# Attention over a block cache: old blocks of the odd groups by way of a copy in DRAM

## The chip, the cores and the metric

The kernel runs on one core of one Trainium2 chip. The metric is the device time of one execution in microseconds; of the kernel before there are three runs and one profiled execution. The trace names the engines PE (TensorE; PEld its weight loads), DVE, ACT, POOL (GpSimd) and SP. SP and POOL each have a queue of DMAs of their own (SP's is queue 1, POOL's queue 0); both are served by the core's 16 DMA engines.

## The reference

The input is x of 64 batches of 32 tokens with 256 features, 2048 tokens in all. Four layers are added to it in turn. Two of them matter here:

```
# layer 1: 32 experts of width 96, 4 of them for each token
x = x + experts(adapter(x))
# layer 2: attention over a cache of blocks of 16 positions, then a feed-forward for 1 token in 8
q, k, v = rms/rope(x Wq), rms/rope(x Wk), x Wv          # 8 query heads, 4 key heads of 32
pos     = kv_lens[:, None] + arange(32)
blk     = block_tables[batch, pos // 16]                # a block number from 0 to 513
k_blocks[blk, :, pos % 16, :] = k ; v_blocks[...] = v   # new tokens are written into the cache
k_all, v_all = k_blocks[block_tables], v_blocks[block_tables]
allowed = (kpos <= pos) & (kpos > pos - 128)
o       = softmax(q k_all / 16 where allowed) v_all
```

A batch needs the 11 blocks around its positions: 8 of the window before them and 3 that its 32 tokens can touch. A block holds 16 positions of 256 floats (keys and values of the 4 heads), 16 KB. Block tables are drawn at random, so a block that one batch writes can be read by another: every changed block has to be written before any window is read.

## The kernel before, in words

All engines' programs are written out by hand and meet through semaphores. A group `g` is 4 batches (128 tokens); there are 16 groups. `gather` is an indirect DMA from POOL; its indices are `win_i` (44 rows of the cache for each group, 4 batches by 11 blocks) and `new_i` (for the same 44 rows the row of `newblk` with the changed block, or a number out of bounds, for which nothing is moved). `newblk` in DRAM holds the 192 blocks that this call's tokens change (`SEGS` = 3 x 64).

The order of the work around the change:

- **Block loop of layer 1** (lines 706 to 814). The 8192 pairs of token and expert lie sorted in `sent_d`; they are worked off in `NBK` = 95 blocks of 128. SP loads a block's rows into a ring of 16 (`sp_block`, at most 4 blocks ahead of PE's transposes, 130 KB each). PE transposes them (line 726), multiplies by the expert's weights (736), transposes (746) and multiplies again (754); DVE scales the result into a ring of 4 output buffers (795), and POOL scatters it to `back_d` (`pool_block`, 811). Before DVE writes a buffer of that ring, it waits for the scatter of the block four before (semaphores `gone0` to `gone3`). Between blocks 16 and 17 SP also loads `l2w` and `raw3` (lines 964, 965).
- **Sums, projections and rope.** POOL adds up pairs, PE projects queries, keys and values, POOL scatters new keys and values to `newblk` (1121). In between, POOL starts the gathers of old blocks for groups 0 to 3 (`old_rows`).
- **Attention.** A group takes three steps before PE can use it. `old_rows(g)` gathers its 44 old blocks, one to a partition, 704 KB, into one of four windows (partitions 0 or 64 onward of `early` or `big`). `new_rows(g)` gathers the changed blocks over them. Then the rows are turned: 8 plain DMAs copy them within SBUF into `kv2[g % 6]`, where a partition is one position, with runs of 1 KB. Four of these are issued by SP (line 990 in its loop over `g`, 96 KB each; for group 0 all eight, line 987), four by POOL (`turn_rows`, 1098, 80 KB each). POOL's order in the loop is: `new_rows(g)`, `turn_rows(g - 1)`, `next_rows(g + 2)`, which waits until the window is free and starts the next gather of old blocks.
- PE, DVE and ACT work on batches `n` in a software pipeline: `keys(n)` (2213, where it waits for the group), `scores(n - 1)` (2224), `probs(n - 4)`, `values(n - 5)` (2246).

Semaphores `gold0` to `gold3` count landed old rows, `gone0` to `gone3` changed rows and POOL's turns, `into0` to `into3` SP's turns; `turned`, `got_new` and `turned_later` give the counts to wait for. `yT` is free from the first layer's end until ACT writes the queries into it (`queries_out`, under the name `qT`).

## Time and profile before

| | us |
|---|---|
| runs | 1062.8, 1054.49, 1064.63 (median 1062.8) |
| profiled execution | 1054.8, span on the core 1053.0 |
| block loop of layer 1 | from 259 to 411 |
| attention loop on PE | from 515.7 to 693.7 |
| mean granted clock of TensorE | 0.913 of full speed |

| engine | busy us | share |
|---|---|---|
| PE | 856.5 | 81% |
| PEld | 666.2 | 63% |
| DVE | 568.8 | 54% |
| POOL | 386.4 | 37% |
| ACT | 362.7 | 34% |

Shares are means over very different stages, so the stretches of single stages say more. The DMA engines move 132.24 MB in the span. In the page's chain of work that ended last, PE has 31% and transfers 10%.

### The profile page before, as it was taken

The numbers are of one execution on the slowest core, as the hardware profiler recorded it, in microseconds if no ns is written. First come the engines' busy times: TensorE is split into PE (matmuls) and PEld (weight loads), VectorE is DVE, ScalarE is ACT, GpSimd is POOL, SyncE is SP. The second block draws the span as 40 slices with busy tenths as digits, with TensorE's granted clock in tenths as the row PEclk, the third lists the DMA queues.
The fourth block names the chain that finished last, engine by engine and source line by source line (L and its number), as shares of the span: only waits on it lengthen the run. The fifth ranks groups of instructions, "written<-read, shape, count | busy, mean of one in ns | idle before, by whom it ended". The sixth has DMA issues, their size and how long they took to land.

```text
span 1053.0 us, 17313 instructions
## 1 busy us (share of the span) xinstructions
PE 856.5 (81%) x5173; PEld 666.2 (63%) x5173; DVE 568.8 (54%) x1669; ACT 362.7 (34%) x1001; POOL 386.4 (37%) x411
## 2 busy tenths in 40 slices
PE   2999998813899995785167697998998989999976
PEld 2787786602788884643156576777646657777765
DVE  6647886550677764267046676944353444443322
ACT  3435342321344442122145676831153233222210
POOL 7200726374566665553524343200047003343000
PEclk9999999965999998888578898996998999999998
DMA  9143205578555553861567797600143203332131
GB/s 350 31 171 69 77 17 203 184 244 233 169 144 160 153 151 101 237 204 60 108 146 166 164 174 155 171 2 0 66 146 107 77 10 90 105 96 83 39 100 60
DMA packets 67243, 132.24 MB, mean 126 GB/s; under 512 B 19652, under 2 KB 48733, under 8 KB 64163
## 3 DMA queue, kind: packets, MB, share of 16 engines
q1 hardware_dynamic: 45747, 74.75, 23.6%
q0 software_dynamic: 20960, 54.53, 19.4%
q10 hardware_dynamic: 448, 1.86, 0.5%
q8 instruction: 46, 0.75, 0.3%
q14 instruction: 42, 0.34, 0.1%
HBM read 87.39 MB, written 43.30 MB: 124 GB/s over the span
## 4 chain that ended last, share of the span: by engine, by line
PE 31%; DMA 10%; issue 4%; DVE 3%; ACT 2%; SPq 1%; POOL 1%; DVEq 0%; POOLq 0%; ACTq 0%
PE ps L458 9%; PE ps L736 5%; PE ps L754 3%; DMA early<-newblk,new_i 3%; DMA big<-newblk,new_i 2%; DMA early<-early 2%; PE ps L2403 2%; PE ps L2358 1%; PE ps L2255 1%; PE ps L2297 1%; SPq L987 1%; DMA early<-big 1%; DMA big<-big 1%; PE ps L2359 1%; DMA early<-in_cache,win_i 1%
## 5 line engine op out<-in xcount | busy, mean ns | idle before, releaser
L820 POOL DMA_INDIRECT sent_d<-mid,slot_i x88 | 98.4, 1119 | 114.8 <-DVE mid L619 68.9
L811 POOL DMA_INDIRECT back_d<-early,mid x95 | 94.6, 996 | 58.1 <-issue 43.6
L754 PE MATMUL ps<-early 96*128 (+1 forms) x346 | 97.7, 383 | 0.0
L492 DVE TENSOR_TENSOR hidl<-work,hidh 128x512 fp32r<-128x512 f32 (+1 forms) x56 | 38.8, 692 | 99.3 <-ACT hidh L485 99.3
L765 ACT ACTIVATE early<-ps 128x256 f32<-128x256 f32 x134 | 51.2, 383 | 116.0 <-PE ps L726 115.8
L736 PE MATMUL ps<-big,early 128*128 x380 | 87.7, 354 | 1.5 <-ACT early L765 1.5
L782 DVE TENSOR_TENSOR early<-early,ps 128x96 f32<-128x96 f32 (+1 forms) x134 | 37.2, 278 | 92.7 <-ACT early L770 71.9
L498 ACT ACTIVATE work<-ps 128x512 f32<-128x512 f32 (+1 forms) x56 | 33.4, 596 | 145.5 <-PE ps L458 145.4
L811 POOL DMA_INDIRECT back_d<-big,mid x39 | 38.4, 984 | 110.5 <-DVE big L795 106.3
L726 PE MATMUL ps<-late,mid 128*128 128x128 f32 x268 | 52.7, 279 | 28.4 <-DMA mid<-sent_d,first_i 26.0
L736 PEld LDWEIGHTS ps<-big,early 128*128 128x128 f32 x380 | 60.7, 193 | 10.3 <-issue 4.6
L726 PEld LDWEIGHTS ps<-late,mid 128*128 128x128 f32 x268 | 38.2, 145 | 43.9 <-issue 27.0
L1840 DVE TENSOR_REDUCE early<-ps 128x2 f32<-128x352 f32 x64 | 33.3, 520 | 57.2 <-PE ps L2224 56.5
L770 ACT ACTIVATE early<-ps 128x96 f32<-128x96 f32 (+1 forms) x134 | 36.1, 270 | 75.1 <-PE ps L736 75.1
L754 PEld LDWEIGHTS ps<-early 96*128 96x128 f32 (+1 forms) x346 | 55.4, 191 | 6.3 <-issue 0.7
L458 PE MATMUL ps<-yhigh,l_high 128*128 128x512 f32 x128 | 54.7, 427 | 4.6 <-DVE ylow L1590 3.1
L736 PE MATMUL ps<-early 128*128 x156 | 54.2, 471 | 3.6 <-ACT early L765 3.6
L2224 PE MATMUL ps<-early 128*128 128x176 f32 x256 | 54.8, 342 | 0.0
L1308 ACT ACTIVATE early<-ps,early 128x176 f32<-128x176 f32 x128 | 50.7, 405 | 10.7 <-DVE early L1844 10.0
L485 ACT ACTIVATE hidh<-work 128x512 fp32r<-128x512 f32 (+1 forms) x56 | 35.1, 628 | 53.0 <-DVE work L1611 44.5
L458 PE MATMUL ps<-ylow,l_high 128*128 128x512 f32 x128 | 50.8, 397 | 0.0
L458 PE MATMUL ps<-yhigh,l_low 128*128 128x512 f32 x128 | 50.8, 397 | 0.0
(398 smaller groups left out, 2093.2 us busy)
## 6 DMA issues: line engine op xcount, KB each, us to landing
mid<-sent_d SPq DMA_DIRECT2D x124, 130.0 KB
big<-back_d SPq DMA_DIRECT2D x16, 512.0 KB
early<-back_d SPq DMA_DIRECT2D x16, 256.0 KB, 3.2
early<-in_w SPq DMA_DIRECT2D x3, 1024.0 KB, 12.1
big<-in_gate SPq DMA_DIRECT2D x1, 3072.0 KB, 11.7
big<-in_up SPq DMA_DIRECT2D x1, 3072.0 KB, 11.6
early<-in_gu SPq DMA_DIRECT2D x1, 2816.0 KB, 10.1
sent_d<-work SPq DMA_DIRECT2D x19, 130.0 KB, 4.0
```

Source lines behind the costliest of these rows:

```text
L458: last = nc.tensor.matmul(out, w, x, start=start and n == 0, stop=stop and n == 2)
L492: nc.vector.tensor_tensor(low[0:w, slot, :], silu[0:w, slot, :], high[slot][0:w, :], ALU.subtract).then_inc(s["hid_ready"], 1)
L726: last = nc.tensor.transpose(ps[:, b % 2, k * P:(k + 1) * P], xblk[b % XRING][:, k * P:(k + 1) * P], ident)
L736: last = nc.tensor.matmul(ps[:, 2 + j % 2, 0:2 * F].rearrange("p (g n) -> p g n", g=2), L.yTb[j % 2][:, k * P:(k + 1) * P], L.gu[:, :, k, ...
L754: last = nc.tensor.matmul(ps[:, 6 + j % 2, 0:D], L.hTb[j % 2][0:f1 - f0, h * P:(h + 1) * P], L.down[0:f1 - f0, h, bass.ds(owners[j] * D, D ...
L765: nc.scalar.activation(L.yTb[b % 2], ps[:, b % 2, 0:2 * P], ACT.Copy).then_inc(s["turn_sb"], 1)
L770: nc.scalar.activation(L.sgb[(b - 1) % 2], ps[:, 2 + (b - 1) % 2, 0:L.F], ACT.Silu)\
L782: nc.vector.tensor_tensor(L.hb[j % 2], L.sgb[j % 2], ps[:, 2 + j % 2, F:2 * F], ALU.mult)\
L811: nc.gpsimd.indirect_dma_start(out=back_d, out_offset=bass.IndirectOffsetOnAxis(ap=xblk[b % XRING][:, D:D + 1].bitcast(I32), axis=0), in_= ...
L820: nc.gpsimd.indirect_dma_start(out=sent_d, out_offset=bass.IndirectOffsetOnAxis(ap=L.slot_i[:, i:i + 1], axis=0), in_=L.rows[c][:, t, n, : ...
L1308: last = nc.scalar.activation(Pex[:, n % 2, h, :], ps[:, 2 + n % 2, h * WK:(h + 1) * WK], ACT.Exp, bias=acol[:, 1, n % 2, h:h + 1], scale= ...
L2224: last = nc.tensor.matmul(ps[:, 2 + n % 2, h * WK:(h + 1) * WK], Qbd[:, (n // 2) % 2, n % 2, h * P:(h + 1) * P], KTs[:, n % 2, :], start=F ...
```

## The change

The old blocks of the eight odd groups are gathered during the block loop into unused rows of `yT` (partitions 0 to 43 and 64 to 107 in turn) and stored by SP to a new DRAM tensor `win_d`. Gather `n` (group `2n + 1`) follows block `6 + 9n` in POOL's program; store `n` stands before the load of block `24 + 9n` in SP's. In attention, an odd group's changed blocks are gathered to a window, scattered from there into `win_d` by the new index `pat_i`, and SP loads the whole group with two plain DMAs from DRAM to `kv2` (4 x 96 KB and 4 x 80 KB). Even groups go as before, now with three windows in turn; odd groups use the fourth. POOL preloads groups 0, 2 and 4 and its loop runs over even groups. ACT's first write of queries waits for the last store.

```diff
+        win_d = nc.dram_tensor("win_d", (NT // 2 * BPT * WK, 2 * KW), F32).ap()
+        pat_i = sb("pat_i", [BPT * WB, NT // 2], I32)
...
+        def slot(g):
+            return 3 if g % 2 else g // 2 % 3
+        STAGE_AT = {6 + 9 * n: n for n in range(NT // 2)}
+        STORE_AT = {24 + 9 * n: n for n in range(NT // 2)}
+        def bounce(n):
+            p0 = n % 2 * 64
+            return yT[:, :, :].rearrange("p k n -> p (k n)")[p0:p0 + BPT * WB, :]
...
             for b in range(FIRSTS, NBK):                                   # SP, block loop
+                if b in STORE_AT:
+                    n = STORE_AT[b]
+                    sp.wait_ge(s["gold3"], staged(n))
+                    if n >= 1:
+                        sp.wait_ge(s["tabld"], stored(n - 1))
+                    sp.dma_start(win_rows[n * BPT * WB:(n + 1) * BPT * WB, :], bounce(n)).then_inc(s["tabld"], 16)
                 sp_block(sp, L1, b)
...
                 sp.wait_ge(s["gone%d" % t], got_new(g))                     # SP, attention
                 if g >= KV2:
                     sp.wait_ge(s["o_ps"], O_CREDIT + BPT * (g - KV2 + 1))
+                if g % 2:
+                    if g >= 3:
+                        sp.wait_ge(s["into3"], turned(g - 2))
+                    for h, (x0, x1) in enumerate(((0, 96), (96, WK))):
+                        sp.dma_start(kv2[g % KV2][0:x1 - x0, h, :, :], win_keys[g // 2][x0:x1, :, :])\
+                            .then_inc(s["into3"], 16)
+                    continue
...
             for b in range(NBK):                                           # POOL, block loop
                 pool_block(pool, L1, b)
+                if b in STAGE_AT:
+                    n = STAGE_AT[b]
+                    if n >= 1:
+                        pool.wait_ge(s["gold3"], staged(n - 1))
+                    if n >= 2:
+                        pool.wait_ge(s["tabld"], stored(n - 2))
+                    gather(bounce(n), a["cache"], win_i[0:BPT * WB, 2 * n + 1:2 * n + 2], s["gold3"])
...
+            def changed_rows(g):
+                p0, half = window(g)
+                if g >= 3:
+                    pool.wait_ge(s["gone3"], got_new(g - 2))
+                gather((early, big)[half][p0:p0 + BPT * WB, 0:ROW], newblk, new_i[0:BPT * WB, g:g + 1], s["gold3"],
+                       bounds_check=SEGS - 1, oob_is_err=False)
+            def put_changed(g):
+                p0, half = window(g)
+                pool.wait_ge(s["gold3"], got_old(g))
+                nc.gpsimd.indirect_dma_start(
+                    out=win_rows, out_offset=bass.IndirectOffsetOnAxis(ap=pat_i[0:BPT * WB, g // 2:g // 2 + 1], axis=0),
+                    in_=(early, big)[half][p0:p0 + BPT * WB, 0:ROW], in_offset=None,
+                    bounds_check=NT // 2 * BPT * WB - 1, oob_is_err=False).then_inc(s["gone3"], 16)
...
-            for g in range(TPC):
-                new_rows(g)
+            pool.wait_ge(s["tabld"], stored(NT // 2 - 1))
+            new_rows(0)
+            changed_rows(1)
+            new_rows(2)
+            new_rows(4)
+            put_changed(1)
             pool.wait_ge(s["qkv_end"], 1)
             nc.gpsimd.memset(pickw, 0.0)
             nc.gpsimd.memset(Qbd, 0.0).then_inc(s["qzero"], 1)
...
-            for g in range(1, TPC):
-                turn_rows(g)
+            turn_rows(2)
...
-            for g in range(TPC, NT):
-                new_rows(g)
-                if g > TPC:
-                    turn_rows(g - 1)
+            for g in range(4, NT, 2):
+                changed_rows(g - 1)
+                turn_rows(g)
                 if g + 2 < NT:
                     next_rows(g + 2)
-            turn_rows(NT - 1)
+                put_changed(g - 1)
+                if g + 2 < NT:
+                    new_rows(g + 2)
+            changed_rows(NT - 1)
+            put_changed(NT - 1)
...
             def queries_out(c):                                            # ACT
+                if c == 0:
+                    act.wait_ge(s["tabld"], stored(NT // 2 - 1))
...
             def windows_new():                                             # DVE
+                place = blkw[:, 0:NT // 2]
+                ch.link(nc.vector.tensor_scalar(place, C["experts"][0:WR, 0:NT // 2], float(WR), C["blockno"][0:WR, :],
+                                                ALU.mult, ALU.add))
+                nc.vector.scalar_tensor_tensor(pat_i[:, :], ix[0:WR, 17:32:2], 1.0 / 16.0, place, ALU.mult, ALU.add)
```

## Rows read from the trace of the kernel before

**Rows 1.** Busy time by stretch: stretch, length, engines, clock, DMA share, GB/s.
```profile
366.00:406.00 40.00, 40.00 (x236) 34.15 (x236) 25.69 (x91) 16.47 (x52) 25.89 (x27) 1.00 0.45 124
286.00:288.00 2.00, 2.00 (x8) 1.76 (x7) 1.25 (x4) 0.51 (x2) 0.20 (x2) 0.50 0.43 132
560.00:580.00 20.00, 13.12 (x160) 11.05 (x160) 10.64 (x47) 9.32 (x40) 7.88 (x11) 0.83 0.73 169
```

**Rows 2.** The chain of waits in attention: start, length, what.
```profile
501.40 6.99 DMA early<-newblk,new_i
...
519.54 12.20 DMA early<-early
532.63 8.90 DMA early<-in_cache,win_i
542.36 0.99 POOL early L1034
...
572.55 11.74 DMA big<-newblk,new_i
...
605.73 13.83 DMA big<-newblk,new_i
```

**Rows 3.** The same chain, its last stretch of attention.
```profile
663.74 0.30 PE ps L2213
...
693.72 0.38 PE ps L2246 x16
```

**Rows 4.** POOL's timeline: start, length, instructions.
```profile
573.55 2.48 POOL L1098 DMA_DIRECT2D early<-big  x4
```

**Rows 5.** Line 1034: landing of the gather started at 465.5, then of 600:620.
```profile
DMA to landing us min/median/max: 8.2/8.2/8.2
...
DMA to landing us min/median/max: 11.2/13.8/16.3
```

**Rows 6.** Line 1121: landing of the scatter started at 468.3, then of 483.2.
```profile
DMA to landing us min/median/max: 6.1/6.1/6.1
...
DMA to landing us min/median/max: 2.4/2.4/2.4
```

**Rows 7.** Tile early, POOL's transfers of attention that write or read it: landing.
```profile
DMA to landing us min/median/max: 12.7/14.5/16.3
```

**Rows 8.** The page's part 6, DMA issues: count, KB each, us to landing.
```profile
early<-back_d SPq DMA_DIRECT2D x16, 256.0 KB, 3.2
```

**Rows 9.** PE's timeline in the block loop: transposes of blocks 16, 17, 20, 94.
```profile
280.01 0.38 PE L726 MATMUL ps<-late,mid 128*128 128x128 f32 x2
...
284.07 0.44 PE L726 MATMUL ps<-late,mid 128*128 128x128 f32 x2 [2.38 <-DMA mid<-sent_d]
...
290.73 0.38 PE L726 MATMUL ps<-late,mid 128*128 128x128 f32 x2
...
403.90 0.38 PE L726 MATMUL ps<-late,mid 128*128 128x128 f32 x2
```

**Rows 10.** Timeline of all engines in the block loop: an output and its scatter.
```profile
341.69 0.47 DVE L795 TENSOR_SCALAR early<-ps,mid 128x256 f32<-128x256 f32 x1
...
342.93 0.98 POOL L811 DMA_INDIRECT back_d<-early,mid  x1 [0.53 <-issue]
```

**Rows 11.** SP's timeline in the block loop.
```profile
275.38 0.45 SPq L964 DMA_DIRECT2D mid<-in_l2w  x1
275.87 0.43 SPq L965 DMA_DIRECT2D low<-in_raw  x1
277.48 121.77 SPq L806 DMA_DIRECT2D mid<-sent_d  x78
```

**Rows 12.** POOL's timeline in the block loop.
```profile
275.46 0.98 POOL L811 DMA_INDIRECT back_d<-early,mid  x1 [0.50 <-issue]
```

**Rows 13.** DVE's timeline in the block loop.
```profile
282.64 0.48 DVE L795 TENSOR_SCALAR early<-ps,mid 128x256 f32<-128x256 f32 x1 [1.90 <-DMA back_d<-early,mid]
```

More of the change, by code:

```diff
@@ L847, in build, with nth, got_old, staged @@
         FIRST_DONE = {name: 48 for name in FIRST}
+        def slot(g):
+            return 3 if g % 2 else g // 2 % 3
+        def nth(g):
+            return g // 2 if g % 2 else g // 6
         def turned(g):
-            return loaded(g % TPC) + TURNED * (g // TPC + (1 if g % TPC else 0))
+            return loaded(slot(g)) + (32 * (nth(g) + 1) if g % 2 else TURNED * (nth(g) + (1 if slot(g) else 0)))
+        def got_old(g):
+            return 16 * (TPC + (NT // 2 if g % 2 else 0) + nth(g) + 1)
         def got_new(g):
-            return landed(g % TPC) + 16 * (g // TPC + 1) + LATER * (g // TPC if g % TPC else max(g // TPC - 1, 0))
+            before = 0 if g % 2 else LATER * (nth(g) if slot(g) else max(nth(g) - 1, 0))
+            return landed(slot(g)) + 16 * (nth(g) + 1) + before
         def turned_later(g):
-            return landed(g % TPC) + 16 * (g // TPC + 1) + LATER * (g // TPC + (1 if g % TPC else 0))
+            return landed(slot(g)) + 16 * (nth(g) + 1) + LATER * (nth(g) + (1 if slot(g) else 0))
+        def staged(n):
+            return 16 * (TPC + n + 1)
+        def stored(n):
+            return 32 + 16 * (n + 1)
+        STAGE_AT = {6 + 9 * n: n for n in range(NT // 2)}
+        STORE_AT = {24 + 9 * n: n for n in range(NT // 2)}
+        LAST = [max(g for g in range(NT) if slot(g) == j) for j in range(4)]
+        win_rows = win_d.rearrange("(r o) n -> r (o n)", o=BLOCK)
+        win_keys = win_d.rearrange("(m q x) n -> m x q n", q=BPT, x=WK)
+        def bounce(n):
+            p0 = n % 2 * 64
+            return yT[:, :, :].rearrange("p k n -> p (k n)")[p0:p0 + BPT * WB, :]
         L1.into0, L1.gone0 = [-16 * len(range(j, FIRSTS, AHEAD)) for j in range(AHEAD)], [0] * ORING
-        L3.into0 = [turned(NT - TPC + j) for j in range(AHEAD)]
-        L3.gone0 = [turned_later(NT - TPC + j) for j in range(ORING)]
+        L3.into0 = [turned(g) for g in LAST]
+        L3.gone0 = [got_new(g) if g % 2 else turned_later(g) for g in LAST]
         gu3 = a["gu3"].rearrange("p (g k n) -> p g k n", g=2, k=KD)
@@ L874, in window @@
         def window(g):
-            return (g % 2) * 64, (g // 2) % 2
+            return slot(g) % 2 * 64, slot(g) // 2
         def rows_of(g, h, q):
@@ L979, in _ @@
             for g in range(NT):
-                t = g % TPC
+                t = slot(g)
                 sp.wait_ge(s["gone%d" % t], got_new(g))
@@ L1082, in old_rows @@
                 gather((early, big)[half][p0:p0 + BPT * WB, 0:ROW], a["cache"], win_i[0:BPT * WB, g:g + 1],
-                       s["gold%d" % (g % TPC)])
+                       s["gold%d" % slot(g)])
+            def changed_rows(g):
[11 more added lines that the diff above has]
+                    bounds_check=NT // 2 * BPT * WB - 1, oob_is_err=False).then_inc(s["gone3"], 16)
             def new_rows(g):
-                t = g % TPC
+                t = slot(g)
                 p0, half = window(g)
-                pool.wait_ge(s["gold%d" % t], 16 * (TPC + g // TPC + 1))
+                pool.wait_ge(s["gold%d" % t], got_old(g))
                 gather((early, big)[half][p0:p0 + BPT * WB, 0:ROW], newblk, new_i[0:BPT * WB, g:g + 1], s["gone%d" % t],
@@ L1092, in turn_rows @@
             def turn_rows(g):
-                t = g % TPC
+                t = slot(g)
                 pool.wait_ge(s["gone%d" % t], got_new(g))
@@ L1110, in _ @@
             old_rows(0)
-            old_rows(1)
+            old_rows(2)
             add_pairs(2)
@@ L1129, in _ @@
                     pool.wait_ge(s["turn_ps"], NBK + NT)
-                    old_rows(2)
-                    old_rows(3)
+                    old_rows(4)
             pool.wait_ge(s["scattered"], 16 * NT)
-            for g in range(TPC):
-                new_rows(g)
+            pool.wait_ge(s["tabld"], stored(NT // 2 - 1))
[4 more added lines that the diff above has]
+            put_changed(1)
             pool.wait_ge(s["qkv_end"], 1)
@@ L1140, in _ @@
             pool.wait_ge(s["fint_sb"], 2)
-            for g in range(1, TPC):
-                turn_rows(g)
+            turn_rows(2)
             def next_rows(g):
-                t = g % TPC
-                if g == TPC:
+                if g == 6:
                     for name in FIRST:
@@ L1149, in next_rows @@
                 else:
-                    pool.wait_ge(s["into%d" % t], turned(g - TPC))
-                    pool.wait_ge(s["gone%d" % t], turned_later(g - TPC))
+                    pool.wait_ge(s["into%d" % slot(g)], turned(g - 6))
+                    pool.wait_ge(s["gone%d" % slot(g)], turned_later(g - 6))
                 old_rows(g)
-            next_rows(TPC)
-            next_rows(TPC + 1)
-            for g in range(TPC, NT):
-                new_rows(g)
-                if g > TPC:
-                    turn_rows(g - 1)
+            for g in range(4, NT, 2):
+                changed_rows(g - 1)
+                turn_rows(g)
                 if g + 2 < NT:
                     next_rows(g + 2)
-            turn_rows(NT - 1)
+                put_changed(g - 1)
[3 more added lines that the diff above has]
+            put_changed(NT - 1)
             pool.wait_ge(s["acc_used"], 2 * NCH + 1)
@@ L2209, in keys @@
                 elif q == 0:
-                    pe.wait_ge(s["into%d" % (g % TPC)], turned(g))
-                    pe.wait_ge(s["gone%d" % (g % TPC)], turned_later(g))
+                    pe.wait_ge(s["into%d" % slot(g)], turned(g))
+                    if g % 2 == 0:
+                        pe.wait_ge(s["gone%d" % slot(g)], turned_later(g))
                 t = g % KV2
```

## Prediction

> **What bounds the kernel now.** I read the table of stretches first, to see in which stages TensorE is full; then the chain of waits over the attention stage; then the timelines of PE, POOL and SP in the block loop and in the attention loop; last the landing times of single transfers.
>
> In the block loop of layer 1 PE is busy without a gap at the high clock, while the DMA engines are 0.45 busy. In the attention loop PE is busy 13 of 20 us, the clock is 0.83 and the DMA share 0.73 [rows 1]. The same two resources stand the other way round in the two stages: one has room for transfers, the other lacks them. The change moves transfers from the second to the first.
>
> The chain of waits through attention is made of transfers alone: the first changed rows, the slow copies of group 0, an old-block gather, then changed-row gathers whose starts lie 33.2 us apart for three groups [rows 2]. That is 11.1 us a group, 22 a pair. Nothing stalls PE after 663.7, the start of group 13 (batch 52); from there 16 loop steps take 30.0 us, 1.87 each, to the last of the values [rows 3]. At that pace a group needs 7.5 us, so 3.6 us a group are waiting.
>
> **What the change takes from attention.** Eight old-block gathers of 704 KB leave the stage, and for odd groups the eight SBUF-to-SBUF copies become two loads. New are a scatter of the changed rows into the copy and its wait. What sets the pace after it is POOL's order, since each step waits for the one before: four copies of even group g, old gather g+2, scatter for g-1, changed rows of g+2 after the old ones have landed, next copies. Per pair:
> - four copies issued, 2.5 us [rows 4], and 0.3 to the next issue;
> - old gather to landing: 8.2 us at best, 16.3 at worst [rows 5]. I take 9.5, near the 8.9 of [rows 2], since a pair loses one gather of two and half its copies;
> - 0.8 us to the next start (532.63 + 8.90 to 542.36), changed rows 7.0 us [rows 2], 0.3 again.
>
> Sum 20.4 us a pair against 22.2. The pace hardly changes. What does is the start: groups 0, 2 and 4 are preloaded and the odd ones lie in DRAM, so the first gather in the loop is for group 6, not 4. It waits for group 0's copies, which landed at 531.7 [rows 2] with twelve POOL copies beside them; now there are four. I take 525 (522 to 531.7). Then the copies of group 6 are issued by 525 + 9.5 + 0.8 + 7.0 + 0.3 + 2.5 = 545.1, those of 14 four pairs later, at 626.7. The odd groups are the late ones: the scatter for group 13 stands behind those copies, starts 0.3 later and lands in 6.1 us like a scatter behind gathers [rows 6], at 633.1; SP's load follows. 256 KB loaded plainly from DRAM landed in 3.2 us, 80 KB copies within SBUF in 12.7 to 16.3 [rows 7, 8]; for 704 KB I take 7, nearer the plain load: 640.2. Before, group 13 began at 663.7, so **attention gives 23 us**. Group 15 follows by 6.1 + 0.3 + 7.0 + 0.3 + 7 behind the scatter of 13, at 653.8, before PE asks for it at 655.2, so it costs nothing; with 3 us more per transfer it would. Bounds: old gather 8.2 gives 30; old gather 13.8 (the middle of the loaded ones) and a start at 531.7 gives a loss of 5.
>
> **What it adds to the block loop.** Eight gathers on POOL's queue, behind blocks 6, 15 ... 69, and eight stores on SP's, ahead of the loads for blocks 24 ... 87. SP runs four blocks ahead of PE and POOL three behind, so store n falls 1.5 blocks after gather n+1: they meet, pair after pair. A block lasts 1.53 us (74 steps from 290.73 to 403.90) [rows 9].
>
> POOL's issue time: a scatter takes 0.98 + 0.3, so a block leaves 0.25 us and nine blocks 2.2, enough for a gather of 1.3. But the scatters behind the gather are late. An output buffer is reused after four blocks: DVE writes at 341.69, the scatter starts at 342.93, the next write is due at 341.69 + 6.1 = 347.8, which leaves the scatter 4.9 us [rows 10]. A free scatter lands in 2.4, one behind gathers in 6.1 [rows 6]; with 1.0 us of late start it is 2.2 us over. DVE then waits, and PE with it a little less.
>
> The stores: the trace has a close case. At 275.4 and 275.9 SP issues 768 and 640 KB between two block loads. The load issued at 277.48 lands at 284.1, PE waits 2.4 us [rows 9, 11], DVE waits 1.9 us for a scatter issued at 275.46, before them and on the other queue [rows 12, 13]; then the clock is 0.50, the lower of its two levels (1.2 GHz), over 286 to 288 [rows 1]. From block 16 to block 20, 10.7 us pass instead of 6.1: 4.6 lost [rows 9]. One gather and one store are 1408 KB too, but not issued at once. So 4.6 is the upper end per pair. The lower is 0, if each half stays within the slack: half of that burst would make the load late by half as much. I take 2.8, made of the 2.2 above and 0.6 for the store and a part of the clock's fall: **8 pairs, 22 us lost** (0 to 37).
>
> The Trainium skill, DMA: Bandwidth & Descriptors, section "Anatomy of one DMA", fits a GpSimd transfer as 2.0 us plus its bytes over 436 GB/s. By it a 704 KB gather would land in 3.7 us, the scatter behind it would be in time, and the time would be that of the first rival. The rows disagree so far: the quickest such gather took 8.2. The same page, section "Why a DMA increments its semaphore by 16 and not by 1", says that a plain copy uses the largest number of engines up to 16 that divides its outer dimension. A store of 44 rows would use 11, and by that rule take 16/11 of the time of one spread over all, about 1 us more a pair, 8 in the sum; no row here shows a store of 44 rows.
>
> The rest: two more DVE operations on 44 partitions, under 1 us together by the 0.47 of a larger one [rows 10]; I put 0.5. ACT's wait for the last store costs nothing: block 87 is loaded some 60 us before the queries are written. SP's wait for a gather lies ten blocks behind it. If stores ran late they would hold the block loads, which is counted above. The zeroing of the query buffer moves behind the first scatter, under the copies of group 0, which have PE waiting anyway.
>
> **Sum.** 1054.8 (profiled) - 23 + 22 + 0.5 = 1054. The median of the runs is 8 above that execution, so 1062.
>
> **Rivals.**
> - *The block loop hides the copies* (0.34). Each half stays in the slack, pairs cost 0.8 us, 6 in all: 1062.8 - 23 + 6 = 1046. For it: a DMA share of 0.45, and a gather that is slow but not bandwidth-heavy. Against: the 6.1 us scatter. It is faster by over 1% as long as a pair costs under 1.5 us.
> - *Every pair is a burst like that at 275* (0.20), stall and slow clock: 8 x 4.6 = 37, so 1077. It decides from 4.2 us a pair (23 + 10.6 over 8). For it: gather and store overlap, and a scatter was held up there even from the other queue. Against: they start some 2 us apart.
> - *The odd groups' detour sets the pace* (0.10): changed rows, scatter, load, each waiting for the last, and old gathers at 13.8 us; attention gives nothing and the block loop still costs 22: 1085. This is also the case in which plain loads are no better than the copies.
>
> **Numbers.** 0.36 for my forecast, in which the two sides cancel. Within 1% (10.6 us, about what a measurement can tell) the kernel is called the same: same 0.36, faster 0.34, slower 0.30. Low end 1036: attention 30, blocks 4. High end 1088: attention 10, blocks 35. The forecast's own range is 1052 to 1073.
>
> **What would show it.** Block loop: the steps of PE's transposes just behind gathers 6 + 9n and stores 24 + 9n longer than 1.53, DVE waiting for scatters, the clock below 1.0; from block 10 to 94 some 20 us more. Attention: the first old gather for group 6 near 525, pairs of about 20 us, the last stall before an odd group. I am wrong if the block loop keeps its length, if the pairs take over 24 us, or if PE never waits after group 5.

## The result, and the profile after

The changed kernel takes 1123.0 us (median of 10 runs, 1117.0 to 1129.8), the kernel before, timed beside it, 1063.0: ratio 1.058, 95% interval 1.054 to 1.061. It is 60 us slower. The forecast was 1062, in a range from 1036 to 1088: wrong, and 35 us above the upper end.

Where it goes can be read from marks on PE, which works through the same stages in both kernels. The first and the last transposes of the block loop, from PE's timeline of the changed kernel (start, length, instruction, and in brackets the idle time before it and who ended it):

```profile
253.51 0.66 PE L728 MATMUL ps<-late,mid 128*128 128x128 f32 x2 [24.93 <-DMA mid<-sent_d,first_i]
...
477.15 0.38 PE L728 MATMUL ps<-late,mid 128*128 128x128 f32 x2
```

| | before | after | predicted change | measured change |
|---|---|---|---|---|
| block loop, first to last transposes | 251.8 to 403.9 = 152.1 | 253.5 to 477.2 = 223.6 | +22 | +71.5 |
| attention, first to last batch of keys | 515.7 to 684.3 = 168.6 | 589.2 to 754.6 = 165.4 | -23 | -3.2 |
| span | 1053.0 | 1123.7 | -0.5 | +70.7 |

These are two single executions. That of the kernel before lies 8 us below its median and that of the changed kernel 2.5 above, so they stand 71 us apart and the medians 60. Single executions differ most in the first 20 blocks: in the kernels here whose block loop is as before, those take 37.9 to 45.0 us, and the 74 steps behind them 113.1 to 113.6. The changed kernel takes 177.5 for these 74 steps, 64.3 more than before, so about that much is the change's.

**The block loop after.** The row of one stretch shows PE busy 144 of 180 us and the mean clock 0.82, where before PE had no gap and the clock was 1.00 [rows 1]. Then one pair of the eight, cut into three stretches (stretch, length, PE, PEld, DVE, ACT, POOL, clock, DMA share, GB/s):

```profile
300.00:480.00 180.00, 143.71 (x681) 113.55 (x679) 81.96 (x288) 47.98 (x152) 81.70 (x83) 0.82 0.55 152
...
299.00:304.00 5.00, 4.31 (x26) 3.43 (x25) 3.09 (x13) 1.93 (x7) 3.61 (x4) 1.00 0.67 188
304.00:314.00 10.00, 3.57 (x18) 2.45 (x18) 2.47 (x9) 0.89 (x3) 2.29 (x3) 0.74 0.60 166
314.00:320.00 6.00, 5.75 (x22) 5.02 (x22) 2.01 (x8) 1.51 (x5) 1.97 (x2) 0.58 0.24 69
```

PE is nearly always busy, then busy 3.6 of 10 us, then nearly always again but at a mean clock of 0.58: behind the stall it is close to 1.2 GHz, the lower of its two levels. The timelines of POOL, SP, DVE and PE name the cause:

```profile
299.47 0.99 POOL L813 DMA_INDIRECT back_d<-early,mid  x1 [1.79 <-DVE early L797]
300.76 0.94 POOL L1075 DMA_INDIRECT yT<-in_cache,win_i  x1 [0.30 <-DVE early L797]
302.01 1.01 POOL L813 DMA_INDIRECT back_d<-early,mid  x1 [0.31 <-DVE early L797]
```
```profile
299.72 0.43 SPq L995 DMA_DIRECT2D win_d<-yT  x1
301.48 13.70 SPq L808 DMA_DIRECT2D mid<-sent_d  x5
```
```profile
300.04 0.47 DVE L797 TENSOR_SCALAR early<-ps,mid 128x256 f32<-128x256 f32 x1
...
313.23 0.48 DVE L797 TENSOR_SCALAR early<-ps,mid 128x256 f32<-128x256 f32 x1 [4.66 <-DMA back_d<-early,mid]
```
```profile
313.41 0.69 PE L728 MATMUL ps<-late,mid 128*128 128x128 f32 x2 [6.20 <-DMA mid<-sent_d]
```

SP stores one group at 299.72, POOL gathers the next at 300.76: the two start 1.0 us apart, where the prediction had some 2. The scatter behind the gather, issued at 302.01, holds the buffer that DVE wrote at 300.04 and needs again four blocks later, at 313.23: it took 11.2 us to land, where the prediction had 6.1 and a slack of 4.9. PE waits at the same time, and 6.20 us long, for the load of block 24, the first that SP issued behind the store, at 301.48: some 11.9 us under way. So both rings run dry in one event. Over the loop (instruction, what it waited for, us in total, times, longest):

```profile
DVE early L797 <- DMA back_d<-early,mid: 46.4, 13, 5.8
PE ps L728 <- DMA mid<-sent_d: 31.5, 16, 6.2
```

**Attention after.** POOL's issues of the even groups' copies give the pace. They start at 621.43 (group 6), 647.10, 669.01, 690.95 and 716.05 (group 14): 94.6 us for four pairs, 23.65 each. One of them (the last row holds the first two of four copies, since the view ends there):

```profile
621.43 2.49 POOL L1161 DMA_DIRECT2D early<-early  x4 [6.49 <-DMA early<-newblk,new_i]
624.22 0.97 POOL L1075 DMA_INDIRECT early<-in_cache,win_i  x1 [0.30 <-issue]
626.93 0.95 POOL L1143 DMA_INDIRECT win_d<-big,pat_i  x1 [1.74 <-DMA big<-newblk,new_i]
633.79 1.00 POOL L1075 DMA_INDIRECT early<-newblk,new_i  x1 [5.91 <-DMA win_d<-big,pat_i]
635.10 1.00 POOL L1075 DMA_INDIRECT big<-newblk,new_i  x1 [0.30 <-issue]
647.10 1.30 POOL L1161 DMA_DIRECT2D big<-early  x2 [11.00 <-DMA early<-newblk,new_i]
```
```profile
633.71 0.84 SPq L1022 DMA_DIRECT2D big<-win_d  x2
634.65 4.29 SPq L1031 DMA_DIRECT2D early<-early  x4
```

The old gather lands at 633.0 and the scatter at 633.7, and together they set off everything at once. The old gather frees the changed rows of the even group in POOL's program (the profile names the scatter there, since it came last). The scatter frees SP's load of the odd group (704 KB), SP's four copies behind it, and the changed rows of the next odd group. In the chain of waits (start, length, what) the changed rows then take 9 to 13 us, not 7.0. The scatters into `win_d` take 6.3 to 9.7, not 6.1, and the old gathers shown 8.8 and 9.9, about the 9.5 that was predicted:

```profile
574.26 10.16 DMA big<-newblk,new_i
...
603.36 9.74 DMA win_d<-big,pat_i
...
633.79 13.01 DMA early<-newblk,new_i
...
649.91 8.79 DMA big<-in_cache,win_i
...
659.54 9.18 DMA big<-newblk,new_i
...
693.74 9.89 DMA early<-in_cache,win_i
...
704.46 11.30 DMA early<-newblk,new_i
...
743.83 5.15 DMA big<-win_d
```

PE's first instruction of group 13, which bears on the prediction's mark for it:

```profile
731.69 0.30 PE L2285 MATMUL ps<-late,early 96*128 96x96 f32 x1 [4.75 <-DMA early<-win_d]
```

### The profile page after: what moved, and what is told of

Same layout as the page of the kernel before. It is cut to its first block, busy times and chain, and to the rows that moved or that the text cites. A ratio compares the mean times of both kernels' runs of the same rounds, so it can differ in the third digit from the quotient of the medians.

```text
span 1123.7 us, 17288 instructions
## 1 busy us (share of the span) xinstructions
PE 891.0 (79%) x5173; PEld 685.9 (61%) x5173; DVE 569.1 (51%) x1671; ACT 363.4 (32%) x1001; POOL 376.6 (34%) x387
## 4 chain that ended last, share of the span: by engine, by line
PE 28%; DMA 14%; DVE 3%; ACT 2%; issue 2%; POOL 1%; DVEq 0%; POOLq 0%; SPq 0%; ACTq 0%
PE ps L460 8%; DMA big<-newblk,new_i 4%; PE ps L738 4%; DMA win_d<-big,pat_i 4%; PE ps L756 3%; DMA early<-newblk,new_i 3%; PE ps L2475 2%; PE ps L2430 1%; PE ps L2327 1%; PE ps L2369 1%; DMA early<-in_cache,win_i 1%; PE ps L2431 1%; DMA big<-in_cache,win_i 1%; PE ps L748 1%; PE ps L728 1%
## 5 line engine op out<-in xcount | busy, mean ns | idle before, releaser
L738 PE MATMUL ps<-big,early 128*128 x380 | 99.5, 392 | 9.3 <-issue 5.1
L756 PE MATMUL ps<-early 96*128 (+1 forms) x346 | 106.3, 410 | 0.0
L728 PE MATMUL ps<-late,mid 128*128 128x128 f32 x268 | 58.7, 305 | 57.2 <-DMA mid<-sent_d 31.5
L738 PEld LDWEIGHTS ps<-big,early 128*128 128x128 f32 x380 | 71.8, 224 | 22.0 <-issue 20.7
L797 DVE TENSOR_SCALAR early<-ps,mid 128x256 f32<-128x256 f32 x95 | 45.2, 476 | 58.4 <-DMA back_d<-early,mid 47.2
L756 PEld LDWEIGHTS ps<-early 96*128 96x128 f32 (+1 forms) x346 | 60.3, 208 | 8.0 <-issue 0.6
```

Source lines behind the costliest of these rows:

```text
L728: last = nc.tensor.transpose(ps[:, b % 2, k * P:(k + 1) * P], xblk[b % XRING][:, k * P:(k + 1) * P], ident)
L738: last = nc.tensor.matmul(ps[:, 2 + j % 2, 0:2 * F].rearrange("p (g n) -> p g n", g=2), L.yTb[j % 2][:, k * P:(k + 1) * P], L.gu[:, :, k, ...
L756: last = nc.tensor.matmul(ps[:, 6 + j % 2, 0:D], L.hTb[j % 2][0:f1 - f0, h * P:(h + 1) * P], L.down[0:f1 - f0, h, bass.ds(owners[j] * D, D ...
L797: nc.vector.tensor_scalar(L.ob[j % ORING], ps[:, 6 + j % 2, 0:D], xblk[j % XRING][:, D + 1:D + 2], None, ALU.mult).then_inc(s["out_sb"], 1)
```

## The experiments

Three questions: which part of the block loop's 71.5 us is whose; by what mechanism; and where attention's gain went. Differences are between medians, with the ratio's 95% interval where it matters. Each kernel was timed beside runs of the kernel before, whose medians lie between 1057.5 and 1063.0. "Loop" is the length between the two marks above, from one execution each.

### Which half costs what in the block loop

Theory A: the gather, which stands on POOL's queue ahead of scatters. Theory B: the store, ahead of the block loads on SP's. Theory C: only both together. First the gathers alone:

```diff
# the kernel before, POOL's block loop; results in yT are not used
+                if b in STAGE_AT:
+                    n = STAGE_AT[b]
+                    if n >= 1:
+                        pool.wait_ge(s["gold3"], staged(n - 1))
+                    gather(bounce(n), a["cache"], win_i[0:BPT * WB, 2 * n + 1:2 * n + 2], s["gold3"])
```


> The kernel before with only the eight staging gathers in the block loop, after blocks 6 + 9n on POOL (their data is not used; no store, attention as before). The changed kernel's block loop is 71 us longer than the one before (transposes of the first to the last block: 223.6 against 152.1). Theory A, the gather on POOL's queue holds the scatters of the output blocks behind it, DVE waits for their buffers and PE for DVE: this run has most of the 71, at least 45. Theory B, the store on SP's queue holds the loads of the next blocks: at most 10 here. Theory C, it takes both at once (they meet 1.5 blocks apart and together fill the engines): 5 to 25 here, and as little from the stores alone.

Measured: 1099.6 us, ratio 1.039 [1.036, 1.042], +39.5; loop 193.1, that is 41.0 longer.

Then the stores alone, of rows that POOL has set to zero before the loop:

```diff
# the kernel before, SP's block loop
+                if b in STORE_AT:
+                    n = STORE_AT[b]
+                    if n >= 1:
+                        sp.wait_ge(s["tabld"], stored(n - 1))
+                    sp.dma_start(win_rows[n * BPT * WB:(n + 1) * BPT * WB, :], bounce(n)).then_inc(s["tabld"], 16)
```


> The kernel before with only the eight stores of 704 KB from yT to DRAM in the block loop, before the loads of blocks 24 + 9n on SP (yT is zeroed by POOL in an idle stretch before the loop; what is stored is not used). Theory A: at most 10 us more than before. Theory B: at least 45. Theory C: 5 to 20.

Measured: 1074.3 us, ratio 1.016 [1.011, 1.021], +14; loop 172.3, 20.2 longer.

And both, with attention as before:

```diff
# the kernel before, with both edits above and the change's waits between gather and store
```


> The kernel before with gathers and stores in the block loop as the changed kernel has them, attention as before (the copy in DRAM is not used). All theories: about 71 us more than before, since the changed kernel's loop is that much longer. A and B: the sum of the two runs before this, within 10 us. C: clearly more than their sum.

Measured: 1122.5 us, ratio 1.058 [1.052, 1.065], +62; loop 220.1, 68.0 longer. By waits, the gathers alone, the stores alone, and both:

```profile
DVE early L796 <- DMA back_d<-early,mid: 36.4, 12, 5.4
PE ps L727 <- DMA mid<-sent_d: 17.5, 9, 2.9
```
```profile
DVE early L796 <- DMA back_d<-early,mid: 16.4, 10, 2.3
PE ps L727 <- DMA mid<-sent_d: 6.2, 6, 1.5
```
```profile
DVE early L796 <- DMA back_d<-early,mid: 49.3, 14, 6.2
PE ps L727 <- DMA mid<-sent_d: 28.3, 16, 2.7
```

The block part alone is the whole loss. Behind block 20, where executions agree, the gathers add 34.2 us, the stores 18.1 and both 59.7. So the gathers make about three fifths of it, the stores a quarter to three tenths, and 7 to 9 us come only from both together; that last part is no more than the scatter of the medians and isn't shown by them. Neither half stays on its own queue: gathers on POOL's queue make PE wait for SP's loads, stores on SP's queue make DVE wait for POOL's scatters. C as a threshold falls, since each half alone already costs. A is nearest and misses its own numbers too: it wanted at least 45 from the gathers and at most 10 from the stores.

How much of an event is stall and how much clock, in the kernel with gathers alone; each row is one step of PE's transposes, that is one block:

```profile
304.33:305.95 1.62, 1.62 (x10) 1.30 (x9) 1.16 (x5) 0.63 (x2) 1.31 (x2) 1.00 1.07 191
305.95:310.88 4.93, 1.84 (x10) 1.17 (x8) 0.45 (x2) 0.63 (x2) 1.38 (x2) 1.00 0.80 166
310.88:313.87 2.99, 2.56 (x10) 1.93 (x11) 2.06 (x8) 0.63 (x2) 1.03 (x1) 0.71 0.40 130
313.87:316.12 2.25, 2.25 (x10) 2.04 (x9) 0.79 (x2) 0.64 (x2) 1.72 (x2) 0.62 0.33 117
```

Against 1.53 a block, the stalled one loses 3.4 us, and the two behind it, at a clock of 0.71 and 0.62, another 2.2. Of these PE idles 0.4 (2.99 - 2.56); the other 1.8 are longer busy time. So the clock adds about half to what idling cost, and makes a third of the 5.6. The two blocks behind these four rows run at 1.00 again.

### The queue or the engines behind it

```diff
# the kernel before, ACT's block loop: the same 704 KB by a plain load on ACT's own queue, nothing on POOL's or SP's
+                if b - 3 in STAGE_AT:
+                    n = STAGE_AT[b - 3]
+                    if n >= 1:
+                        act.wait_ge(s["tabld"], stored(n - 1))
+                    act.dma_start(bounce(n), a["cache"][n * 500:n * 500 + BPT * WB, :]).then_inc(s["tabld"], 16)
```


> As e1_gathers, but the eight gathers of 704 KB into yT are replaced by plain loads of 44 cache rows of 16 KB each, issued by ACT on its own queue at the same blocks (fixed rows, data not used). e1 cost 39 us and its scatters of outputs stood behind the gather on the same queue. Theory Q, the cost is that queue's order (a scatter waits for the gather before it): this run costs at most 14 us, like the stores of e2_stores, which had the scatters to themselves too. Theory S, the cost is that 704 KB keep the shared DMA engines busy, whichever queue they come from: 30 to 45 us.

Measured: 1093.1 us, ratio 1.031 [1.025, 1.037], +33; loop 191.2, nearly that of the gathers. PE waits 19.4 us for block loads and DVE 21.3 for scatters, though nothing stands ahead of either on its queue. So most of the cost doesn't come from the order on a queue but from what lies behind the queues. That these are the DMA engines fits the next run, but no run separates them from the memories they reach. Nor was the order on POOL's queue varied by itself: a plain load of fixed rows took the place of a gather as well. Both together are worth the 6 us between the two kernels (2 us in the loop).

```diff
-                    act.dma_start(bounce(n), a["cache"][n * 500:n * 500 + BPT * WB, :]).then_inc(s["tabld"], 16)
+                    act.dma_start(bounce(n), a["cache"][n * 500:n * 500 + 48, :]).then_inc(s["tabld"], 16)
```


> As e5_plain_act with 48 rows instead of 44 (768 KB instead of 704). 48 is a multiple of 16 and 44 is not. If a copy of 44 rows runs on 11 of the 16 engines only, as the Trainium skill has it, each carries 4 rows, against 3 on each of 16 here: this run then lands sooner and costs less than e5 although it moves more. If the rows are spread evenly in both, it costs as much or 1 to 3 us more.

Measured: 1106.6 us, ratio 1.046 [1.040, 1.052], +47. My expectation failed with the sign: 9% more bytes cost 13.5 us more. DMA queues over 255 to 430 (queue, packets, MB, share of 16 engines), 44 rows and then 48:

```profile
q10 hardware_dynamic: 440, 5.77, 13.6%
```
```profile
q10 hardware_dynamic: 512, 6.29, 20.1%
```

The 48-row loads take half as much engine time again, for 9% more bytes. Behind block 20 the difference stands too: 146.0 us with 44 rows and 159.7 with 48.

### One bulk transfer, or the bytes as such

```diff
# the kernel with plain loads of 44 rows: 32 loads of 11 rows (176 KB), two blocks apart
-        STAGE_AT = {6 + 9 * n: n for n in range(NT // 2)}
+        STAGE_AT = {6 + 9 * n + 2 * q: 4 * n + q for n in range(NT // 2) for q in range(4)}
-                    act.dma_start(bounce(n), a["cache"][n * 500:n * 500 + BPT * WB, :]).then_inc(s["tabld"], 16)
+                    q0 = n % 4 * 11
+                    act.dma_start(bounce(n // 4)[q0:q0 + 11, :], a["cache"][n * 125:n * 125 + 11, :]).then_inc(s["tabld"], 16)
```


> As the kernel with plain loads of 44 rows (704 KB) on ACT's queue in the block loop (33 us above before), but the same bytes in 32 loads of 11 rows (176 KB), two blocks apart. Theory of slack: a block load or scatter is late only because one bulk transfer holds the engines for longer than the few us of slack in the rings; a quarter of it is over in 2 to 3 us and costs nearly nothing: 0 to 10 us above before. Theory of bytes: the loop has no room for 5.6 MB more however they are cut: 25 us or more above before.

Measured: 1092.3 us, ratio 1.032 [1.026, 1.038], +33. By the number this is the theory of bytes, but the timeline says otherwise (ACT, its queue, PE):

```profile
301.95 0.30 ACTq L1276 DMA_DIRECT2D yT<-in_cache  x1
...
306.97 0.38 ACT L766 ACTIVATE early<-ps 128x256 f32<-128x256 f32 x1 [2.86 <-DMA yT<-in_cache]
...
307.49 0.91 PE L737 MATMUL ps<-big,early 128*128 x4 [1.19 <-ACT early L766]
```

ACT waited for the load of 301.95, which took 4.6 us, before it issued the next, and PE waited for ACT. The experiment measured its own wait (PE waited for a block load only once, 5.0 us). Again with the wait four loads back:

```diff
-                    if n >= 1:
-                        act.wait_ge(s["tabld"], stored(n - 1))
+                    name, base = (("tabld", 32), ("tokld", 32), ("destld", 16 * NEWB + 16), ("segst", 32))[n % 4]
+                    if n >= 4:
+                        act.wait_ge(s[name], base + 16 * (n // 4))
```


> As the kernel with 32 loads of 11 rows on ACT's queue in the block loop, which stands 33 us above before, but ACT waits for a load only before the fourth one after it. In that kernel ACT itself waited for landings (2.86 us at 306.97) and PE waited for ACT and never for a block load, so it measured my wait. Theory of slack: small transfers fit into the rings' slack; without ACT's waits 0 to 10 us above before. Theory of bytes: the loop has no room for 5.6 MB more however they are cut: then PE and DVE wait for block loads and scatters again, and 25 us or more above before.

Measured: 1082.2 us, ratio 1.021 [1.011, 1.031], +25 between the medians; loop 176.7, 24.6 longer. Both theories miss. But the loss now lies in two places. One is a single step:

```profile
286.60 0.38 PE L727 MATMUL ps<-late,mid 128*128 128x128 f32 x2
296.79 0.69 PE L727 MATMUL ps<-late,mid 128*128 128x128 f32 x2 [8.52 <-DMA mid<-sent_d]
```

That is the place where before too SP issues 1408 KB [rows 11]; up to block 20 this execution is 11.5 us behind the one of the kernel before, though 6 us of that is within what the kernels with an untouched loop differ by. In the 74 steps behind it the loss is 13.2 us, where the loads of 704 KB lost 32.9. So behind block 20 cutting helps by more than half, and a 176 KB piece still costs 0.5 us each. Over the whole loop it saves a third (24.6 against 39.1), and the intervals of the two kernels' times overlap. A part of the loss is that a bulk transfer lasts longer than the rings reach, and a part goes with the bytes; how they divide over the whole kernel isn't shown.

### Where attention's gain went

```diff
# the changed kernel without gathers and stores in the block loop
+            sp.wait_ge(s["tabld"], 32)                     # layer 0: one plain copy within DRAM, 5.6 MB
+            sp.dma_start(win_rows, a["cache"][0:NT // 2 * BPT * WB, :]).then_inc(s["tabld"], 16)
```


> The changed kernel without its staging: no gather or store in the block loop; instead one plain copy of 5.6 MB of the cache's first blocks into the DRAM copy during layer 0, so the old blocks of the odd groups are the wrong ones, but attention moves the same bytes by the same steps. My prediction had this part 23 us faster than before. The traces of the two kernels have attention only 3 us shorter (from the end of the block loop to the end of attention). If the stage is slow by its own chain (changed rows, scatter, load of an odd group one after the other), this run is 0 to 6 us faster than before; if it was only held back by what the block loop left behind, it is 15 to 25 us faster.

Measured: 1055.0 us, ratio 0.995 [0.992, 0.998], -5; keys last 167.3 us. With the staging for nothing, the change would give 5 us, not 23. The next three kernels start from this one. All four leave out the right old blocks for the odd groups; the two after this one leave out more.

```diff
# SP: from group 3 on
+                        x1 = x1 if g == 1 else x0 + 2
                         sp.dma_start(kv2[g % KV2][0:x1 - x0, h, :, :], win_keys[g // 2][x0:x1, :, :])\
```


> As the attention-part kernel (no staging in the block loop, one bulk copy early, 1055.0 us), but from group 3 on SP loads only two rows of each half of an odd group instead of 704 KB, so odd groups compute with stale keys. In the changed kernel the changed-row gathers land in 9.0 to 13.0 us, where my sum took 7.0. Theory L: they are slow because SP's 704 KB load, released by the same scatter, is issued with them; without it they land in about 7 us, pairs take 19 to 20 us instead of 23.65, and the kernel gains 12 to 20 us on 1055. Theory G: they are slow because two gathers of changed rows, one for the even and one for the odd group, now stand behind each other on POOL's queue; then they still need 10 us or more and the gain is under 5 us.

Measured: 1040.5 us, ratio 0.985 [0.980, 0.990]: 14.6 below the 1055.0; keys 150.2 us.

```diff
# POOL: changed_rows and put_changed of odd groups
+                rows = BPT * WB if g == 1 else 2
-                gather((early, big)[half][p0:p0 + BPT * WB, 0:ROW], newblk, new_i[0:BPT * WB, g:g + 1], s["gold3"],
+                gather((early, big)[half][p0:p0 + rows, 0:ROW], newblk, new_i[0:rows, g:g + 1], s["gold3"],
```


> As the attention-part kernel, but from group 3 on the gather of the odd group's changed rows and their scatter into the DRAM copy move 2 rows instead of 44; the load of 704 KB stays, and even groups keep everything. Odd groups get no changed blocks. Theory G (the second gather and the scatter are what slows the chain): gain 12 to 20 us on 1055, changed rows of even groups land in 7 to 8 us. Theory L (the load does it): gain under 6 us, changed rows still at 9 us or more.

Measured: 1040.4 us, ratio 0.984 [0.977, 0.990]; keys 151.3 us. Each theory's own gain came in its own experiment, so neither excludes the other. What has to be read beside it is the changed rows of the even groups, on which POOL's copies wait. From the chains of waits, two of each: the attention part, with the small load, with the small detour:

```profile
560.82 13.36 DMA early<-newblk,new_i
609.26 8.65 DMA early<-newblk,new_i
```
```profile
561.10 9.38 DMA early<-newblk,new_i
582.99 7.46 DMA big<-newblk,new_i
```
```profile
562.76 9.09 DMA early<-newblk,new_i
606.21 8.60 DMA early<-newblk,new_i
```

Over groups 6 to 14 they take 8.7 to 13.4 us in the attention part, 6.7 to 9.6 with the small load and 8.6 to 9.2 with the small detour; pairs take 23.3, 21.3 and 21.5 us. So taking away either neighbour removes the slowest ones, and only the load's absence brings some near the 7.0 of the prediction; the 7 to 8 us that the second theory wanted did not come. Counted from the first keys, group 14's copies start 11 us earlier in both. The rest of the gain isn't in these transfers: each experiment also shortens the odd group's own way, by its load or by its scatter. How much slower the changed rows are for which neighbour stays open.

```diff
# POOL's loop over even groups, in the attention part
                 turn_rows(g)
-                if g + 2 < NT:
-                    next_rows(g + 2)
+                if g == 4:
+                    next_rows(6)
                 put_changed(g - 1)
+                if g + 4 < NT:
+                    next_rows(g + 4)
                 if g + 2 < NT:
                     new_rows(g + 2)
```


> As the attention-part kernel, but the old rows of an even group are gathered one pair earlier, behind the scatter, so that their landing is off POOL's chain of waits. If that chain of one wait after another sets the pace, 8 us a pair go and 15 to 30 us are gained on 1055. If the transfers themselves set it (the DMA engines are 0.66 to 0.7 busy), they only move beside the changed rows and slow them: gain 0 to 6 us, 1049 to 1055. The second is what the version with early staging and this order suggests (4 us).

Measured: 1044.7 us, ratio 0.988 [0.983, 0.993], 10.3 below the 1055.0; keys 159.5 us. Both numbers missed: it lies between. The old gathers behind the first left the chain, but with the changed rows beside them two of them land in 11.0 and 12.8 us, where they took 8.6 to 9.1, so part of the gain was given back.

### Staging in layer 0 instead

These three compute everything. The first moves all gathers and stores of the staging into layer 0, through the buffer `stage` there, in two batches of four:

```diff
# POOL, ahead of the scatters of the first chunk; four more ahead of those of the second
+            def stage_old(n):
+                if n >= 2:
+                    pool.wait_ge(s["tabld"], stored(n - n % 2 - 1))
+                gather(bounce(n), a["cache"], win_i[0:BPT * WB, 2 * n + 1:2 * n + 2], s["gold3"])
# SP: stores 0 to 3 ahead of dest_d, 4 to 7 ahead of shift
+            def store_old(n):
+                if n % 2 == 0:
+                    sp.wait_ge(s["gold3"], staged(n + 1))
+                sp.dma_start(win_rows[n * BPT * WB:(n + 1) * BPT * WB, :], bounce(n)).then_inc(s["tabld"], 16)
```


> The changed kernel with its staging moved out of the block loop into layer 0, where the DMA engines are 0.01 to 0.21 busy (90 to 150 us): old rows of the odd groups are gathered into two places of the stage buffer and stored from there to DRAM, in pairs, before the expert weights are loaded. Correct output. The block loop should be as before (152 us), attention as in e4_attention_part: 3 to 7 us faster than before. If the stores or the waits they bring on POOL and SP delay the first scatters of rows (from 107 us) or the index chain at 135 us, that gain is lost: 0 to 10 us slower.

Measured: 1077.3 us, ratio 1.019 [1.015, 1.023]. The block loop is intact (113.6 us behind block 20, before 113.2), but begins at 271.7 instead of 251.8: on SP, the load of `shift` stood behind the stores, went out at 175.55 instead of 164.41, and DVE waited 18.3 us for it.

The second is that kernel with POOL's order of the experiment above, old rows a pair earlier.

> o1_early_stage with one change in attention: old rows are gathered two even groups ahead (g + 4 in place of g + 2, after the scatter of the odd group's changed rows), so their landing is off POOL's chain. My account of attention after the change: a pair of groups lasts 23.7 us because POOL waits for the old gather (9 to 10 us) and then for the changed rows (9 to 13). If that is right, a pair falls to about 15 us, where PE sets the pace (2 x 7.5), and this run is 15 to 30 us faster than o1. If the transfers themselves are the limit (DMA share 0.7), the changed rows land as much later as the old ones are taken out: within 5 us of o1.

Measured: 1073.0 us, ratio 1.013 [1.008, 1.019], 4 us better. That is the number of the transfers as the limit; the same order gave 10.3 us in the attention part, so this pair of kernels doesn't decide it.

The third also spreads the batches, so that SP's index loads go ahead of stores:

```diff
# POOL
-                if c == 1:
-                    for n in range(4, NT // 2):
+                if c in (1, 2):
+                    for n in range(2 * c + 2, 2 * c + 4):
                         stage_old(n)
# SP: stores 4 and 5 stay ahead of shift, 6 and 7 go behind the token table, ahead of l1_gate
```


> A version that computes everything: staging of the odd groups' old blocks in layer 0 in four batches of two, one before and one behind the first chunk's scatters, one behind each of the next two, the stores on SP placed so that its loads for the index chain don't wait behind them; attention with the old rows gathered one pair earlier. The version with two batches of four began the block loop 20 us late, since those loads stood behind stores. If that is the whole cost of staging there, the block loop begins within 5 us of before's 251.8 and the time is that of the attention part with the earlier gather, 1045, plus up to 5: 1045 to 1052. If the layer itself is slowed by 11 MB more of transfers, 1060 or more.

Measured: 1060.5 us, ratio 1.005 [1.002, 1.008]: 3 us above before, which is within 1%, and the number expected if layer 0 itself is slowed. The loop begins at 260.7, 8.9 late, not within 5; keys take 156.8 us, 11.8 less than before. It is 62 us better than the change and does not beat the kernel before. None of the kernels that compute everything does.

## Why the prediction was wrong, step by step

- **Failed: 2.8 a pair, "made of the 2.2 above and 0.6 for the store and a part of the clock's fall".** A pair costs 8.9 us (71.5 / 8). Alone, a gather costs 5.1 (41.0 / 8) and a store 2.5 (20.2 / 8); with both and attention as before a pair costs 8.5 (68.0 / 8), 0.9 more than the two. The mechanism named was there, a scatter later than its slack of 4.9. Its size was off: 8.8 us to DVE's go-ahead behind a gather alone (302.51 to 311.30), 11.2 with a store beside it, against the 6.1 of [rows 6], which is a scatter behind gathers in a stretch where no block loads run. And the clock, which the prediction knew from [rows 1], was given at most 0.6, together with the store, where it is a third of an event: 1.8 of 5.6 us.
- **Failed: 4.6 as the upper end per pair.** The burst of [rows 11] was taken as the worst case because it has 1408 KB too. But it is two plain loads on one queue, with no gather among the scatters, and happens once. The rows that spoke were the landings of [rows 5], 11.2 to 16.3 for a gather beside other transfers: such a gather is longer under way than the 4.9 us of DVE's slack and the four blocks, 6.1 us, that SP is ahead.
- **Failed: each queue costed by itself.** I weighed the gather against POOL's scatters and the store against SP's loads. The runs show each half stopping the other's ring.
- **Failed: changed rows at 7.0.** The row at 501.40 in [rows 2] was taken, from a moment with little else under way. The same group has 11.74 and 13.83 for the same transfer within the loop, and the pace of 22.2 a pair was made of those. In the changed kernel those of the even groups take 9.0 to 13.0; pairs take 23.65, not 20.4, and not even the 22.2 of before. That makes group 14's copies 13.0 us late, and the start another 5.3 (621.43 + 2.49 - 73.5 = 550.4, against 545.1); together the 18 by which group 13 missed its mark (731.69 - 73.5 = 658.2, against 640.2).
  The 73.5 is the distance between the two starts of attention, 589.2 and 515.7.
- **Right:** the first old gather at 525 (599.20 - 73.5 = 525.7), old gathers of 9.5 behind the first (8.7 to 9.9; the first took 11.9), and the last stalls before odd groups 13 and 15. On the way to group 13 two errors cancel, by luck: the scatter took 7.6 us where 6.1 was taken, the load 5.3 where 7 was.
- **Wrong, without effect on the time:** "with 3 us more per transfer it would", of group 15. Its own numbers leave 1.4 us in all (655.2 - 653.8), not 3 for each transfer; it waited 0.75. And [rows 7] was taken for 80 KB copies within SBUF. The 12.7 and 16.3 us are the landings of two gathers of 704 KB, started at 622.61 and 609.51; the copies have no landing of their own in that view. In the chain of waits before, they take 7.3 to 10.4 us behind group 0. The load's 7 us rested on the plain load of [rows 8] and is not touched.
- **The rivals.** "Every pair is a burst" was the nearest, with the right mechanism and half its price. "The odd groups' detour sets the pace" described attention (gain 3.2, forecast for it nothing), and was given 0.10. What held the time was both at once, with prices above the upper ends. The upper end of 1088 had 35 us for the blocks and 10 for attention; 71.5 and 3.2 lie beyond both.
- **The rule for GpSimd transfers.** The quickest landing of a staged gather in the block loop was 7.6 us, the median 11.3, the slowest 12.9. The Trainium skill, DMA: Bandwidth & Descriptors, section "Anatomy of one DMA", has a fit by which it would take an estimated 3.7 us; the rows disagree, and the rival named beside it, that the block loop hides the copies, fell.
- **The rule on the number of engines.** 44 rows took 13.6% of 16 engines, 48 rows 20.1%, and cost 13.5 us more. By the rule of the Trainium skill, DMA: Bandwidth & Descriptors, section "Why a DMA increments its semaphore by 16 and not by 1", 44 rows use 11 engines and 48 use 16. The packets agree, if each engine in use adds one: 440 are eight times 44 + 11, and 512 eight times 48 + 16. The prediction drew from it that a store on 11 engines is worse. For loads the sign is the other way; that this is because engines stay free for the others is argued and not shown, and no run varies the rows of a store.

What stays open: which share of a piece's 0.5 us is the transfer and which ACT's issue, how the 7 to 9 us of the two halves together divide between overlap and a lower clock, and which of attention's transfers slows which. A deeper ring of output buffers, which would test the slack directly, wasn't tried.

## What to carry to other kernels

Full engines beside a DMA share of 0.45 did not mean room for bulk transfers: what counts is the slack in us of each ring (here 4.9 us and four blocks) against how long one added transfer is under way beside the others (here 8 to 13), on whatever queue it stands. Take a duration for a moved transfer from a row with the same neighbours, not from the quickest row of its kind, and add the clock's fall to each stall. And run one half of such a move by itself first: the gathers alone show well over half of the loss.

## What the runs showed of the hardware

- A plain load of 704 KB on a third queue cost the loop 33 us over eight, gathers on POOL's queue 39.5: queue and kind of transfer together were worth 6 us, the transfer itself the rest.
- 48 rows of 16 KB cost 13.5 us more than 44 over eight loads, at 20.1% instead of 13.6% of the engines' time.
- A load of 176 KB on ACT's queue took at most 4.6 us to land beside the block loads.
- Behind the stalled block at 305.95 in the kernel with gathers alone the granted clock was 0.71 and 0.62 over the next two blocks, and then 1.00 again. Behind PE's wait of 6.20 us in the changed kernel it was 0.58 over 6 us; the lower of its two levels is 0.50 (1.2 GHz).
